# Edge attributes stay in the input's order: gated filters made in that order and gathered by edge number in the gru phase

## The chip, the cores and the metric

The kernel runs on one core of one Trainium2 chip. The metric is the device time of one execution in microseconds (us). The kernel before takes 4336.8 us, the median of 3 runs (4334.44 to 4338.79).

## The reference, cut to what matters

A graph of 50000 nodes with 128 features and 12500 directed edges (`src`, `dst`, sorted by `dst`) passes four residual layers, each behind a layer norm and a ReLU. The third layer is the one that the change touches; `edge_attr_128` has one row of 128 floats for each edge and enters nowhere else.

```python
h = jnp.maximum(_layernorm(x, axis=-1), 0.0)
x = x + _L0_gnn_ref(h, edge_index, ...)          # three mean-aggregating layers
h = jnp.maximum(_layernorm(x, axis=-1), 0.0)
x = x + _L1_gnn_ref(h, edge_weight, src, dst, ...)  # two weighted means and a gated recurrent unit
h = jnp.maximum(_layernorm(x, axis=-1), 0.0)
# _L2_gnn_ref(h, edge_attr_128, ...):
node_hidden = node_features @ W_node + b_node
gate = jax.nn.sigmoid(edge_features @ W_gate + b_gate)
filt = edge_features @ W_filt + b_filt
neighbors = jnp.take(node_hidden, edge_indices[:, 1], axis=0)
messages = gate * filt * neighbors
sums = jax.ops.segment_sum(messages, edge_indices[:, 0], num_segments=n)
# then the mean, batch norm and ReLU; the fourth layer is a sum over neighbours and two products
```

So `gate * filt` depends on the edge's attributes alone, not on any node.

## The kernel before, in words

The program is a chain of phases with a barrier behind each: setup, order, dense, keys, enter, degrees, sum0, layer, sum1, layer, sum2, join, fwd, reverse, gru, nodes, filter, last. Dense works on all 50000 nodes; most others work on 12800 slots of edges, 100 tiles of 128 partitions, in an order sorted by destination or by source. A record of each slot holds the number of its edge in the input (`R_EDGE`) and places in other tables. `gather` (L639) is an indirect DMA that POOL (GpSimd) issues, one row for each partition; SP issues the plain DMAs.

Inside a phase each engine runs a list of stages written out by hand: `timetable(slots, {...})` gives each stage a slot, and `rounds` lets each engine go through the slots in order, with several lanes (buffer sets) shifted against each other: 5 lanes in enter and reverse, 4 in gru. An engine executes its stages strictly in this order, so a stage that waits holds up all behind it. In gru the stages named in `AHEAD` are issued one round earlier.

Four phases are touched.

Order (L658): SP loads the edges' end points, then copies `edge_attr_128` in ten pieces into the third column block of the table `packed` (L714 to L716). POOL gathers for each of the 100 tiles of 125 edges the two rows of `x` (L739 to L747); SP stores them into the first two column blocks of `packed` (L720). There are ten buffers (`PAIRS`), so the gathers of the eleventh tile wait for the first store.

Enter (L1595): for each of the 100 tiles POOL gathers the edges' rows of `packed`, 3 x 128 floats, into `x` (L1614 to L1619), after the lane's earlier `x` has been normalized and stored. SP issues four DMAs for each tile: the keys (L1630), `kept` with the two node rows (L1634), `edge_rows` with the attributes in the order of slots (L1635), and the message (L1639). VectorE, ScalarE and TensorE compute a layer norm, the products of the first layer and the degrees.

Reverse (L1915): a segment sum by source over 25 sets of four tiles (gather by POOL, compare by VectorE, multiply by TensorE, keep by ScalarE, store by SP), and beside it the edge work, 50 pairs of tiles in three buffers (`EDGE_BANKS`): SP loads a pair of `edge_rows` (e load, L1964), TensorE turns it (e turn) and multiplies it with both weight matrices (e products), ScalarE copies the turned tile (e copy) and makes the gate (e tanh), VectorE makes the gated filter (e filter), SP stores it to `filter` (e store, L1968), in the order of slots. `pair_rows` (L1944) names the rows of a pair.

Gru (L2087): for each of 100 tiles POOL issues three gathers (`load0` of `into`, `load1` and `load2` of `from`) and makes two reciprocal roots (`rstd1`, `rstd2`); SP loads `into` and the tile's rows of `filter` (L2149 to L2152) and stores two results; TensorE runs the gates. VectorE's stage "own" waits for `node` of TensorE and for the filter's landing, then makes `own` and the message (L2208 to L2210).

Of the kernel before, what the change touches and what calls it, by code (L numbers as in the profile page):

```python
# [12 lines left out]
P = 128  # L13
# [644 lines left out]
def phase_order(nc, c, a, d, e):  # L658
# [10 lines left out]
    with ExitStack() as ctx:  # L669
# [34 lines left out]
        fetched, packed, attributes_packed = ([w.sem(f"{n}{i}") for i in range(PAIRS)] for n in ("fetched", "packed", "attributes"))  # L704
        packed_rows = d["packed"].rearrange("(p t) c -> p t c", t=TILES)

        with nc.Block() as block:
            @block.sync
            def _(sp):
# [4 lines left out]
                for i in range(PAIRS):  # L714
                    rows = slice(i * (N_EDGES // PAIRS), (i + 1) * (N_EDGES // PAIRS))
                    sp.dma_start(d["packed"][rows, 2 * D:3 * D], a["edge_attr_128"][rows]).then_inc(attributes_packed[i], 16)  # L716
                for t in range(TILES):
                    i, n = t % PAIRS, t // PAIRS
                    sp.wait_ge(fetched[i], 32 * (n + 1))
                    sp.dma_start(packed_rows[:, t, 0:2 * D], ends[:, i, :, :].rearrange("p u d -> p (u d)")).then_inc(packed[i], 16)  # L720
                for i in range(PAIRS):
                    sp.wait_ge(attributes_packed[i], 16)
# [872 lines left out]
def phase_enter(nc, c, d, a, g):  # L1595
# [5 lines left out]
    with ExitStack() as ctx:  # L1601
        w = Work(nc, ctx, "enter")
        x, h, hT, message = w.sb("x", [P, 3, D]), w.sb("h", [P, 2, D]), w.sb("hT", [P, 2 * P]), w.sb("message", [P, D])
# [7 lines left out]
        with nc.Block() as block:  # L1611
            @block.gpsimd
            def _(pool):
                def load(l, j):  # L1614
                    if again(j):
                        pool.wait_ge(act_done[l], count(AC, j - 1, "h"))
                        pool.wait_ge(kept[l], 32 * j)
# [6 lines left out]
            def _(sp):  # L1624
# [7 lines left out]
                def keep(l, j):  # L1632
                    sp.wait_ge(loaded[l], 16 * (j + 1))
                    sp.dma_start(tile_rows(d["kept"], AT(l, j)), x[l][:, 0:2, :]).then_inc(kept[l], 16)  # L1634
                    sp.dma_start(tile_rows(d["edge_rows"], AT(l, j)), x[l][:, 2, :]).then_inc(kept[l], 16)  # L1635
# [6 lines left out]
                for l in range(LANES):  # L1642
                    sp.wait_ge(stored[l], 16 * ROUNDS)
                    sp.wait_ge(kept[l], 32 * ROUNDS)
# [270 lines left out]
def phase_reverse(nc, c, d):  # L1915
# [5 lines left out]
    with ExitStack() as ctx:  # L1921
# [8 lines left out]
        e, eT, g, f = (v.sb(n, [P, 2, D]) for n in ("e", "eT", "g", "f"))  # L1930
# [13 lines left out]
        def pair_rows(table, q):  # L1944
            return table[2 * q * P:2 * (q + 1) * P].rearrange("(u p) d -> p u d", p=P)

        with nc.Block() as block:
            @block.sync
            def _(sp):
# [11 lines left out]
                def e_load(q, b, m):  # L1961
                    if m:
                        sp.wait_ge(turned[b], m)
                    sp.dma_start(e[b][:, :, :], pair_rows(d["edge_rows"], q)).then_inc(e_loaded[b], 16)  # L1964
# [21 lines left out]
            def _(dve):  # L1986
# [9 lines left out]
                def e_filter(q, b, m):  # L1996
                    dve.wait_ge(gated[b], m + 1)
                    if m:
                        dve.wait_ge(e_stored[b], 16 * m)
                    nc.vector.scalar_tensor_tensor(f[b][:, :, :], g[b][:, :, :], 1.0,  # L2000
                                                   e_bank[b][:, 0:512].rearrange("p (u c) -> p u c", u=2)[:, :, D:2 * D],
# [5 lines left out]
            def _(pe):  # L2007
# [9 lines left out]
                def e_turn(q, b, m):  # L2017
# [3 lines left out]
                    turn_pair(pe, c, e_bank[b], e, b).then_inc(turned[b], 1)  # L2021

                def e_products(q, b, m):
                    pe.wait_ge(copied[b], m + 1)
                    biases = c.bias3[:, B_GATE:B_FILT + 1, :].rearrange("a b d -> a (b d)")
                    pe.matmul(e_bank[b][:, 0:512], c.ones3[:, :], bc(biases, 2), start=True, stop=False)
# [460 lines left out]
```

## Time and profile before

| | us |
|---|---|
| median of 3 runs | 4336.8 |
| the profiled execution | 4335.24 |
| its span | 4333.6 |
| first and last gather of order | 69.0 to 388.1 |
| first and last gather of enter | 1643.0 to 1876.7 |
| first and last gather of reverse | 2754.9 to 2884.1 |
| gathers of gru (`from`) | 2919.9 to 3560.0 |

Over the whole span TensorE is busy for 74%, VectorE 65%, POOL 63% and ScalarE 56%, with a mean granted clock of TensorE of 0.812 of full speed. These shares are means over phases with different limits, so the profile is read phase by phase: the busy times in a stretch, the waits of each engine there, and the order in time of single instructions.

In rows of the timeline the first number is the start in us from the span's beginning and the second the duration; `128*128 128x256 f32` is the shape; brackets hold the idle time just before the instruction and what released it. POOL, DVE (VectorE), ACT (ScalarE), PE (TensorE) and PEld (its weight load) are engines; SPq is the queue of SP, whose durations are the time of issuing. A line of busy times names its stretch and length, then the busy us (and instructions) of PE, PEld, DVE, ACT and POOL, TensorE's mean granted clock as a share of full speed, the mean busy share of the 16 DMA engines, and GB/s. q1 is the DMA queue that SP fills, q0 the one that POOL's gathers use.

### The profile page before, as it was taken

The page shows a single profiled execution, that of the slowest core. Times are in us where ns is not written, and L with a number is a line of the kernel's source. Part 1 is how long each engine was busy: PE and PEld are TensorE (multiplying, and loading weights), DVE is VectorE, ACT ScalarE, POOL GpSimd, SP SyncE. Part 2 cuts the span into 40 slices and gives each one's busy share as a digit, 9 for nine tenths or more (in the row PEclk, how much of TensorE's full clock was granted, in tenths as well). Part 3 has the DMA queues.
Part 4 walks back from the last instruction along what each step waited for, and adds up shares of the span by engine and source line. Part 5 has one row for each costly group of instructions (what it writes and reads, how often), then busy time and mean ns, then how long its engine had stood idle before and what let it go on. Part 6 is the DMA issues. An engine that isn't in the chain of part 4 may idle for free. (4 is left out here: it accounts for less than half of the span.)

```text
span 4333.6 us, 73131 instructions
## 1 busy us (share of the span) xinstructions
PE 3225.8 (74%) x14725; PEld 2051.4 (47%) x14725; DVE 2822.2 (65%) x13568; ACT 2406.4 (56%) x6759; POOL 2713.1 (63%) x2628
## 2 busy tenths in 40 slices
PE   4992999999999975765757502669999994477752
PEld 2551566666666644554545402445555553233332
DVE  4991888888888856754547586326666662276742
ACT  2661999999999965652423387235666662122210
POOL 4886888888888843414426063456666665677756
PEclk8995999999999986777978756789999995555555
DMA  3332111111111127767879686663333333333332
GB/s 103 88 82 74 31 50 45 44 44 49 44 44 48 46 36 186 221 179 115 120 155 163 186 115 163 184 164 72 80 78 80 80 75 102 99 93 92 93 109 70
DMA packets 598213, 422.69 MB, mean 98 GB/s; under 512 B 143828, under 2 KB 546055, under 8 KB 598022
## 3 DMA queue, kind: packets, MB, share of 16 engines
q1 hardware_dynamic: 471478, 284.57, 23.1%
q0 software_dynamic: 73744, 110.04, 16.4%
q10 hardware_dynamic: 52800, 26.22, 2.1%
q14 instruction: 155, 1.27, 0.1%
q8 instruction: 36, 0.59, 0.1%
HBM read 243.67 MB, written 185.31 MB: 99 GB/s over the span
## 5 line engine op out<-in xcount | busy, mean ns | idle before, releaser
L1555 ACT ACTIVATE dense_h<-dense_x,dense_shift,dense_rstd 125x128 f32<-125x128 f32 x1600 | 657.9, 489 | 110.0 <-DVE dense_shift L1542 110.0
L1533 POOL TENSOR_TENSOR dense_rstd<-dense_mv,power 125x4 f32<-125x4 f32 x400 | 420.5, 1053 | 137.2 <-DVE dense_mv L1529 134.4
L639 POOL DMA_INDIRECT layer_near<-into,rec_by_dst x200 | 201.1, 1005 | 308.9 <-POOLq L65 216.1
L1523 DVE BATCH_NORM_STATS2 dense_stats<-dense_x 125x6 f32<-125x128 f32 x1600 | 348.7, 280 | 12.7 <-DMA dense_x<-x 2.4
L639 POOL DMA_INDIRECT gru_out<-from,rec_by_dst x200 | 207.2, 1036 | 178.2 <-PE gru_right L1585 154.7
L639 POOL DMA_INDIRECT order_ends<-x,order_keys x200 | 255.2, 1276 | 69.0 <-issue 60.4
L410 PE MATMUL dense_bank<-ident,dense_h 125*128 125x125 f32 x1600 | 228.6, 274 | 90.8 <-ACT dense_h L1555 89.1
L410 PEld LDWEIGHTS dense_bank<-ident,dense_h 125*128 125x128 f32 x1600 | 188.0, 143 | 150.6 <-ACT dense_h L1555 100.2
L639 POOL DMA_INDIRECT dense_near<-starts,entry x200 | 229.1, 1146 | 47.9 <-issue 44.4
L639 POOL DMA_INDIRECT filter_near<-from,rec_by_dst x200 | 208.2, 1041 | 64.1 <-issue 60.7
L447 PE MATMUL dense_bank<-dense_gT,whhT 128*128 128x500 f32 x400 | 212.3, 613 | 13.8 <-ACT dense_r L511 6.7
L1811 ACT ACTIVATE layer_hT<-layer_bank 128x256 f32<-128x256 f32 x200 | 76.8, 384 | 243.2 <-PE layer_bank L1585 242.8
L639 POOL DMA_INDIRECT join_near<-into,rec_by_dst x100 | 99.7, 997 | 167.5 <-PEq L1849 108.8
L639 POOL DMA_INDIRECT enter_x<-packed,rec_by_dst x100 | 100.0, 1000 | 160.8 <-DMA edge_rows<-enter_x 87.9
L639 POOL DMA_INDIRECT rev_msg<-reverse,rec_by_src x100 | 100.0, 1000 | 130.3 <-POOLq L65 100.1
L856 PE MATMUL order_work<-order_history,order_onloTf 128*128 128x391 f32 x400 | 178.9, 529 | 0.0
L1133 PE MATMUL fwd_bank<-fwd_msg,fwd_equal 128*128 128x128 f32 x200 | 29.7, 305 | 190.7 <-DVE fwd_equal L1120 190.7
L1529 DVE BATCH_NORM_AGGREGATE dense_mv<-dense_stats 125x2 f32<-125x9 f32 x1600 | 158.8, 161 | 17.1
L1585 PE MATMUL layer_bank<-ident,layer_s 128*128 128x128 f32 x400 | 92.3, 316 | 91.2 <-DVE layer_s L1789 90.0
L1591 PE MATMUL layer_bank<-wrT,layer_hT 128*128 128x256 f32 x400 | 136.9, 427 | 5.2 <-ACT layer_hT L1811 4.2
L823 ACT ACTIVATE order_history<-order_hist 128x391 f32<-128x391 f32 x200 | 101.2, 506 | 64.5 <-PE order_work L845 33.3
L2208 DVE TENSOR_TENSOR gru_own<-gru_right,bias 128x256 f32<-128x256 f32 x100 | 42.5, 425 | 144.4 <-PE gru_right L2290 144.4
(395 smaller groups left out, 10450.4 us busy)
## 6 DMA issues: line engine op xcount, KB each, us to landing
into<-sums ACTq DMA_DIRECT2D x100, 256.0 KB
dense_x<-x SPq DMA_DIRECT2D x100, 224.0 KB
out<-dense_y SPq DMA_DIRECT2D x100, 224.0 KB
sum_msg<-message SPq DMA_DIRECT2D x75, 256.0 KB
kept<-enter_x SPq DMA_DIRECT2D x100, 128.0 KB
message<-layer_message SPq DMA_DIRECT2D x200, 64.0 KB, 6.6
layer_x<-kept SPq DMA_DIRECT2D x100, 128.0 KB
kept<-gru_own SPq DMA_DIRECT2D x100, 128.0 KB
```

Of the source, the lines that this page charges most:

```text
L410: last = pe.transpose(bank[l][:, i * ND:(i + 1) * ND], src[l][:, i, :], c.ident[0:ND, 0:ND])
L447: pe.matmul(bank[l][:, 0:GROUP], c.whhT[:, g, :], gT[l][:, :], start=True, stop=True).then_inc(pe_done[l], 1)
L639: return pool.indirect_dma_start(out=out, out_offset=None, in_=table, in_offset=bass.IndirectOffsetOnAxis(ap=index, axis=0), bounds_check= ...
L823: nc.scalar.activation(history[l][:, :], hist[k][:, 0:NHI], ACT.Copy).then_inc(act_done[l], 1)
L856: pe.matmul(work[l][:, 0:NHI], onloTf[l][:, :], history[l][:, :], start=True, stop=False)
L1523: last = v.bn_stats(self.stats[l][:, i, 0:6], src[:, i, :])
L1529: last = v.bn_aggr(self.mv[l][:, i, :], self.stats[l][:, i, :])
L1533: return pool.tensor_tensor(self.rstd[l][:, :], self.mv[l][:, :, 1], c.power[0:self.p, 0:self.u], ALU.pow)
L1555: last = self.nc.scalar.activation(out[l][:, i, :], src[:, i, :], ACT.Relu, bias=self.shift[l][:, i:i + 1], scale=self.rstd[l][:, i:i + 1])
L1585: last = pe.transpose(out[:, i * P:(i + 1) * P], src[l][:, i, :], c.ident[:, :])
L1591: pe.matmul(bank[:, 0:2 * D], hT[:, 0:P], both, start=True, stop=True)
L1811: nc.scalar.activation(hT[l][:, :], bank[l][:, 0:2 * P], ACT.Relu).then_inc(act_done[l], 1)
```

## The change

The attributes are no longer copied into `packed`, whose rows become 2 x 128 floats; the gather of enter fetches two column blocks and its store of `edge_rows` is gone, with the table. In reverse the edge work reads `edge_attr_128` itself, in the order of the input: 50 pairs of 250 rows over 125 partitions (`ND`), two consecutive rows of 512 bytes for each partition, where a pair was 256 rows over 128 partitions. Its results go to `filter` in the same order. In gru the tile's rows of `filter` are fetched by edge number with a gather on POOL, in the slot 184 (before: 204, on SP).

```diff
@@ phase_order
-        fetched, packed, attributes_packed = ([w.sem(f"{n}{i}") for i in range(PAIRS)] for n in ("fetched", "packed", "attributes"))
+        fetched, packed = ([w.sem(f"{n}{i}") for i in range(PAIRS)] for n in ("fetched", "packed"))
...
-                for i in range(PAIRS):
-                    rows = slice(i * (N_EDGES // PAIRS), (i + 1) * (N_EDGES // PAIRS))
-                    sp.dma_start(d["packed"][rows, 2 * D:3 * D], a["edge_attr_128"][rows]).then_inc(attributes_packed[i], 16)
                 for t in range(TILES):
                     i, n = t % PAIRS, t // PAIRS
                     sp.wait_ge(fetched[i], 32 * (n + 1))
-                    sp.dma_start(packed_rows[:, t, 0:2 * D], ends[:, i, :, :].rearrange("p u d -> p (u d)")).then_inc(packed[i], 16)
+                    sp.dma_start(packed_rows[:, t, :], ends[:, i, :, :].rearrange("p u d -> p (u d)")).then_inc(packed[i], 16)
                 for i in range(PAIRS):
-                    sp.wait_ge(attributes_packed[i], 16)
                     sp.wait_ge(packed[i], 16 * TILES // PAIRS)
@@ phase_enter
-        x, h, hT, message = w.sb("x", [P, 3, D]), w.sb("h", [P, 2, D]), w.sb("hT", [P, 2 * P]), w.sb("message", [P, D])
+        x, h, hT, message = w.sb("x", [P, 2, D]), w.sb("h", [P, 2, D]), w.sb("hT", [P, 2 * P]), w.sb("message", [P, D])
...
-                        pool.wait_ge(kept[l], 32 * j)
+                        pool.wait_ge(kept[l], 16 * j)
...
                     sp.wait_ge(loaded[l], 16 * (j + 1))
-                    sp.dma_start(tile_rows(d["kept"], AT(l, j)), x[l][:, 0:2, :]).then_inc(kept[l], 16)
-                    sp.dma_start(tile_rows(d["edge_rows"], AT(l, j)), x[l][:, 2, :]).then_inc(kept[l], 16)
+                    sp.dma_start(tile_rows(d["kept"], AT(l, j)), x[l][:, :, :]).then_inc(kept[l], 16)
@@ phase_reverse
-        e, eT, g, f = (v.sb(n, [P, 2, D]) for n in ("e", "eT", "g", "f"))
+        e, g, f = (v.sb(n, [ND, 2, D]) for n in ("e", "g", "f"))
+        eT = v.sb("eT", [P, 2, ND])
...
         def pair_rows(table, q):
-            return table[2 * q * P:2 * (q + 1) * P].rearrange("(u p) d -> p u d", p=P)
+            return table[2 * q * ND:2 * (q + 1) * ND].rearrange("(p u) d -> p u d", p=ND)
...
-                    sp.dma_start(e[b][:, :, :], pair_rows(d["edge_rows"], q)).then_inc(e_loaded[b], 16)
+                    sp.dma_start(e[b][:, :, :], pair_rows(a["edge_attr_128"], q)).then_inc(e_loaded[b], 16)
...
-                    turn_pair(pe, c, e_bank[b], e, b).then_inc(turned[b], 1)
+                    for i in range(2):
+                        last = pe.transpose(e_bank[b][:, i * ND:(i + 1) * ND], e[b][:, i, :], c.ident[0:ND, 0:ND])
+                    last.then_inc(turned[b], 1)
...
-                    pe.matmul(e_bank[b][:, 0:512], c.ones3[:, :], bc(biases, 2), start=True, stop=False)
+                    pe.matmul(e_bank[b][0:ND, 0:512], c.ones3[:, 0:ND], bc(biases, 2), start=True, stop=False)
                     for i in range(2):
-                        last = pe.matmul(e_bank[b][:, i * 2 * D:(i + 1) * 2 * D], eT[b][:, i, :], c.wgf[:, :, :].rearrange("p g d -> p (g d)"),
+                        last = pe.matmul(e_bank[b][0:ND, i * 2 * D:(i + 1) * 2 * D], eT[b][:, i, :], c.wgf[:, :, :].rearrange("p g d -> p (g d)"),
                                          start=False, stop=i == 1)
...
-                    nc.scalar.activation(g[b][:, :, :], SELF(e_bank[b]), ACT.Tanh, scale=0.5).then_inc(gated[b], 1)
+                    nc.scalar.activation(g[b][:, :, :], SELF(e_bank[b][0:ND, :]), ACT.Tanh, scale=0.5).then_inc(gated[b], 1)
@@ phase_gru
-                             "rstd2": 161, "h": 165, "h5": 180, "h5 act": 196, "filt": 204, "turn h5": 212, "h5T": 220,
+                             "rstd2": 161, "h": 165, "h5": 180, "h5 act": 196, "filt": 184, "turn h5": 212, "h5T": 220,
...
+                def load_filter(l, j):
+                    if again(j):
+                        pool.wait_ge(dve_done[l], count(DV, j - 1, "message"))
+                    gather(pool, filt[l][:, 0, :], d["filter"], index_of(c.rec[BY_DST], at(l, j), R_EDGE), c.bound[N_EDGES - 1])\
+                        .then_inc(filter_loaded[l], 16)
+
-                rounds(pool, STAGES, {"load0": load(into, 0, "into", R_SRC_IN), "load1": load(out, 0, "from", R_SRC_OUT),
+                rounds(pool, STAGES, {"filt": load_filter, "load0": load(into, 0, "into", R_SRC_IN), "load1": load(out, 0, "from", R_SRC_OUT),
...
-                def load_filter(l, j):
-                    if again(j):
-                        sp.wait_ge(dve_done[l], count(DV, j - 1, "message"))
-                    sp.dma_start(filt[l][:, 0, :], tile_rows(d["filter"], at(l, j))).then_inc(filter_loaded[l], 16)
...
-                rounds(sp, STAGES, {"loads": load, "filt": load_filter, "store": store}, n_rounds, FEW, ahead=AHEAD)
+                rounds(sp, STAGES, {"loads": load, "store": store}, n_rounds, FEW, ahead=AHEAD)
@@ build
-    d["packed"] = table("packed", N_EDGES, 3 * D)
-    d["edge_rows"] = table("edge_rows", SLOTS, D)
+    d["packed"] = table("packed", N_EDGES, 2 * D)
...
-    d["filter"] = table("filter", SLOTS, D)
+    d["filter"] = table("filter", N_EDGES, D)
```

## Rows read from the trace of the kernel before

**Rows 1.** Engine busy times by stretch (us): enter, reverse, gru.
```profile
1700.00:1740.00 40.00, 28.48 (x131) 22.78 (x132) 28.16 (x163) 25.31 (x84) 16.79 (x18) 0.72 0.76 219
2800.00:2840.00 40.00, 33.33 (x164) 23.60 (x165) 13.01 (x47) 18.33 (x59) 30.55 (x32) 0.96 0.87 225
3100.00:3200.00 100.00, 100.00 (x409) 57.97 (x408) 68.68 (x347) 61.52 (x199) 67.67 (x76) 1.00 0.34 79
```

**Rows 2.** Timeline of POOL in order: start, us, operation, [idle before <-releaser].
```profile
105.29 1.27 POOL L639 DMA_INDIRECT order_ends<-x,order_keys  x1 [4.76 <-DMA packed<-order_ends]
106.86 1.27 POOL L639 DMA_INDIRECT order_ends<-x,order_keys  x1 [0.31 <-issue]
```

**Rows 3.** Timeline of SP in order: the ten attribute copies.
```profile
66.29 31.16 SPq L716 DMA_DIRECT2D packed<-edge_attr  x10
```

**Rows 4.** Line of `gather` (L639): count, min/median/max ns, first to last start.
```profile
L639 POOL DMA_INDIRECT enter_x<-packed,rec_by_dst x100: 993/998/1098, 1643.0 to 1876.7; - x100
...
L639 POOL DMA_INDIRECT rev_msg<-reverse,rec_by_src x100: 993/997/1053, 2754.9 to 2884.1; - x100
...
DMA to landing us min/median/max: 3.3/3.5/6.8
```

**Rows 5.** Waits of SP's queue from 1670 to 1870: total us, times, longest.
```profile
SPq L1639 <- ACT enter_message L1706: 0.2, 1, 0.2
```

**Rows 6.** Timeline of SP in enter: one tile's four issues.
```profile
1696.37 0.41 SPq L1630 DMA_DIRECT2D enter_keys<-key_rows  x1
...
1697.49 0.33 SPq L1635 DMA_DIRECT2D edge_rows<-enter_x  x1
1698.03 0.33 SPq L1639 DMA_DIRECT2D message<-enter_message  x1
1698.57 0.41 SPq L1630 DMA_DIRECT2D enter_keys<-key_rows  x1
```

**Rows 7.** Timeline of TensorE in reverse: first and last set's multiplies.
```profile
2765.46 0.85 PE L2014 MATMUL rev_bank<-rev_msg,rev_equal 128*128 128x128 f32 x3
...
2897.76 1.05 PE L2014 MATMUL rev_bank<-rev_msg,rev_equal 128*128 128x128 f32 x8
```

**Rows 8.** Timeline of all engines in reverse: the edge work's loop.
```profile
2877.50 0.38 PE L1585 MATMUL edges_bank<-ident,edges_e 128*128 128x128 f32 x2
...
2883.67 1.03 SPq L1964 DMA_DIRECT2D edges_e<-edge_rows  x2
...
2887.62 0.44 PE L1585 MATMUL edges_bank<-ident,edges_e 128*128 128x128 f32 x2 [0.19 <-DMA edges_e<-edge_rows]
```

**Rows 9.** Timeline of POOL in gru.
```profile
3203.59 1.00 POOL L639 DMA_INDIRECT gru_into<-into,rec_by_dst  x1 [0.30 <-issue]
3206.24 1.00 POOL L639 DMA_INDIRECT gru_out<-from,rec_by_dst  x1 [1.65 <-PE gru_right L1585]
```

**Rows 10.** Timeline in enter: one lane's buffer, from gather to gather.
```profile
1761.41 1.00 POOL L639 DMA_INDIRECT enter_x<-packed,rec_by_dst  x1 [0.98 <-DMA edge_rows<-enter_x]
...
1765.59 0.48 DVE L1523 BATCH_NORM_STATS2 enter_stats<-enter_x 128x6 f32<-128x128 f32 x2
...
1768.61 0.33 SPq L1634 DMA_DIRECT2D kept<-enter_x  x1
...
1772.69 1.00 POOL L639 DMA_INDIRECT enter_x<-packed,rec_by_dst  x1 [0.72 <-DMA edge_rows<-enter_x]
```

**Rows 11.** DMA queues from 106 to 115 (order): packets, MB, share of 16 engines.
```profile
q1 hardware_dynamic: 974, 0.96, 31.0%
q0 software_dynamic: 386, 0.32, 13.9%
```

**Rows 12.** DMA queues from 2760 to 2880 (reverse), same columns.
```profile
q1 hardware_dynamic: 37047, 19.33, 58.0%
q0 software_dynamic: 2939, 6.03, 22.8%
```

**Rows 13.** Timeline of VectorE in gru: the first reader of the filter's tile.
```profile
3209.53 0.43 DVE L2208 TENSOR_TENSOR gru_own<-gru_right,bias 128x256 f32<-128x256 f32 x1 [1.34 <-PE gru_right L2290]
```

More of the change, by code:

```diff
@@ L1643, in _ @@
                     sp.wait_ge(stored[l], 16 * ROUNDS)
-                    sp.wait_ge(kept[l], 32 * ROUNDS)
+                    sp.wait_ge(kept[l], 16 * ROUNDS)
             @block.vector
@@ L1912, with phase_reverse @@
 EDGE_BANKS = 3
-def phase_reverse(nc, c, d):
+def phase_reverse(nc, c, d, a):
     STAGES = timetable(70, {"load": 0, "e load0": 1, "e load1": 2, "e turn0": 12, "e copy0": 14, "e products0": 16, "e tanh0": 18,
@@ L2000, in e_filter @@
                     nc.vector.scalar_tensor_tensor(f[b][:, :, :], g[b][:, :, :], 1.0,
-                                                   e_bank[b][:, 0:512].rearrange("p (u c) -> p u c", u=2)[:, :, D:2 * D],
+                                                   e_bank[b][0:ND, 0:512].rearrange("p (u c) -> p u c", u=2)[:, :, D:2 * D],
                                                    ALU.add, ALU.mult).then_inc(filtered[b], 1)
@@ L2048, in e_copy @@
                         act.wait_ge(produced[b], m)
-                    nc.scalar.activation(eT[b][:, :, :], e_bank[b][:, 0:2 * P].rearrange("p (u d) -> p u d", u=2), ACT.Copy).then_inc(copied[b], 1)
+                    nc.scalar.activation(eT[b][:, :, :], e_bank[b][:, 0:2 * ND].rearrange("p (u d) -> p u d", u=2), ACT.Copy).then_inc(copied[b], 1)
                 def e_tanh(q, b, m):
@@ L2459, in build @@
             phase_sum(nc, c, d, "fwd", BY_DST, d["message"], c.inv[BY_DST][1], "into", sums)
-        phase_reverse(nc, c, d)
+        phase_reverse(nc, c, d, a)
         phase_gru(nc, c, d)
```

## The prediction

> **What bounds the kernel now.** The kernel is a chain of phases with a barrier behind each, so its time is a sum of stretches, and each stretch has its own bound. I read first the busy time of the engines in a piece of three of the four phases that the diff touches [rows 1]. In the enter phase no engine is above 0.71 of the time and the DMA engines are at 0.76. In reverse the DMA engines are at 0.87. In gru TensorE is busy for 100.00 of 100 us at the full clock (2.4 GHz). The dense phase and all sums are not touched.
>
> Then I asked in each of the four, with order as the first, what ends the waits.
>
> Order: POOL gathers the two end rows of each tile, 200 gathers of 1.27 us with a gap of 0.31, some 316 us in which it outlasts the phase's other engines, and has one wait, 4.76 us for the first landing of a packed row set [rows 2]. That store stood on SP behind the ten attribute copies, which occupy the queue from 66.29 for 31.16 us [rows 3].
>
> Enter: 100 tiles go by from 1643.0 to 1876.7, 2.36 us each [rows 4]. SP waits for 0.2 us in 200 us [rows 5]; it issues its four DMAs of a tile back to back, from 1696.37 to 1698.57 in 2.20 us [rows 6]. So SP's issue is the bound, and POOL's wait for the edge rows' landing follows from it.
>
> Reverse: multiplies of one set of four tiles begin at 2765.46 for the first set and at 2897.76 for the last, 132.3 / 24 = 5.51 us a set [rows 7]. POOL's gathers go from 2754.9 to 2884.1 [rows 4], 129.2 / 99 = 1.305 us or 5.2 a set, so they run ahead. What sets the 5.51 is the edge work, a loop over two sets: turn at 2877.50, the load of two sets later at 2883.67, its turn at 2887.62, which waited for that landing [rows 8]. That is 10.12 us for two sets, of which 3.95 are the load.
>
> Gru: POOL waits for TensorE in every tile, 1.65 us before the gather that needs "turn out" [rows 9].
>
> **The change, part by part.**
>
> Order: the ten copies leave SP, the first packed store follows its gather at once, and the gather behind it keeps the plain issue gap: 4.76 - 0.30 = -4.5 us. POOL's pace is otherwise the same.
>
> Enter: the edge store leaves SP and the gathered row goes from 1.5 KB to 1 KB. SP's tile becomes shorter by 1698.03 - 1697.49 = 0.54 us [rows 6], 2.36 - 0.54 = 1.82. What is late next is the ring of a lane's buffer [rows 10]: gather at 1761.41, its statistics (so it had landed) at 1765.59, kept store at 1768.61, the lane's next gather at 1772.69, so 11.28 us for five tiles. The stores' part, 4.08 us, loses the 0.52 by which the edge store went out after the kept store, 3.56. The gather's part, 4.18 us, loses some with a third of its bytes; gathers of 64 KB land in 3.5 us at the median [rows 4], I take 3.85. That is 7.4 us without SP's wait of 3.0. This wait can't vanish: in SP's order the message store of the tile four before stands ahead of each kept store, and that message needs its compute. With 2.7 us left for it the ring closes at 10.1 us, 2.02 a tile. The busiest engines need less, VectorE 28.16 / 16.9 = 1.66 and TensorE 1.68 us at a clock of 0.72 [rows 1]. Bounds: 1.82 (SP alone), 2.25 (the ring stays as it is). I take 2.02, as SP's wait has room today and the ring's DMAs get lighter: 100 x 0.34 = -34 us (-54 to -11).
>
> Reverse: the edge loads and stores keep their number (50 and 50) but go over 125 partitions. The trace of before has 125-row DMAs of 1 KB rows, the packed stores, and at 106 to 115 us they stand in a backlog: SP's queue q1 is then busy for 31.0% of 16 engines, which is five engines at 99%, 974 packets in 9 us [rows 11]. So such a DMA runs on five engines, 0.310 x 16 x 9 / 974 = 45.8 ns a packet, 25 packets each, 1.15 us, and the next one queues behind it. The Trainium skill (DMA: Bandwidth & Descriptors, "Why a DMA increments its semaphore by 16 and not by 1") says why: a DMA of SP's queue is split over the largest number up to 16 that divides the outer dimensions, and over the lowest-numbered engines; 125 gives 5, and with that rule loads and stores meet on the same five. The 31.0% agrees; that loads do the same no row shows.
>
> A set has two loads and two stores, 4 x 1.15 = 4.6 us on these five. The rest of q1, the sums' store of 256 KB and the keys of 128 KB, is 384 of 896 KB a set, 43% of its 58.0% today [rows 12], so 0.249 x 5.51 = 1.4 us. Together 6.0 us a set, more than the 5.51 of now. The gathers (q0, 22.8%, 1.3 us a set) run beside: in the backlog they had 13.9% while q1 lost nothing [rows 11]. Bounds: 5.51 (hidden) and 7.2 (q0 adds all of its time, 6.0 + 1.26). I take 6.2, the queue's 6.0 and a little for its gaps: 25 x 0.69 = +17 us (0 to +42). The smaller matmuls lie beside this.
>
> Gru: 100 loads leave SP, which waits there anyway, and become POOL gathers between "load0" and the next "load2". One costs 1.00 + 0.30 us and the spare is 1.65 - 0.30 = 1.35 [rows 9], so it fits with 0.05 us a tile left. Behind it on POOL stand load2 and both rstd. Its new wait, for an old message, is over long before. VectorE's "own" waits for the landing, and the statistics and gate work queue behind that. The gather can start at 3204.9, the tile's own starts at 3209.53 [rows 13], 4.6 us later; 3.5 is the median landing [rows 4]. I book 0 (bounds 0 and +22: an order-phase gather takes 1.57 with its gap [rows 2], 0.22 too much, 100 times; SP has nothing to give, so no gain).
>
> Sum against the profiled execution, 4335.2 us: -4.5 - 34 + 17 = 4313.7. The median is 1.6 above that execution, so **4315**.
>
> **Rivals.**
>
> Five engines don't bind (R1). The edge work hides its DMAs or loads take other engines; reverse stays at 5.51. For it: the loop's load is only 3.95 of 10.12 us. Against: 6.0 us of work on one queue. 4315 - 17 = 4298.
>
> Five engines bind hard (R2, slower). Reverse, all edge DMAs: if the two queues take turns on the five, and a KB costs what q1 pays in reverse, 0.58 x 16 x 120 us / 19.33 MB = 57.6 ns [rows 12], an edge DMA takes 1.475 us on five engines and a set 4 x 1.475 + 1.4 + 1.3 = 8.6 us. (8.6 - 5.51) x 25 = +77 us, 4315 - 17 + 77 = 4375. It eats the whole gain from 7.1 us a set and decides for slower from 7.4. For it: the DMA engines are at 0.87 today. Against: the backlog's full 31.0% beside gathers. The Trainium skill (same page, "Queues, rings and completion order") has an engine take turns between its queues packet by packet; by that the set would be 7.2 us and the kernel 4340. The backlog row speaks for less.
>
> POOL becomes gru's bound (R3). From 1.35 us a gather on; at 1.57 it is +22, 4337. For it: 99% of POOL's time is then planned. Against: POOL's lateness is caught by VectorE's wait of 1.34 us for TensorE before each own [rows 13].
>
> Enter stays on its ring (R4), 2.25 us a tile: the edge store was not what mattered. 4315 + 23 = 4338. For it: POOL already waits for landings; against: SP's 0.2 us of wait.
>
> **How the numbers follow.** A run of this kernel tells 0.2% (8.7 us) from no change. Forecast 0.45 (own range 4302 to 4328), R1 0.18, R2 0.12, R3 0.12, R4 0.13. Faster by over 0.2% is below 4328: 0.42 of the forecast, R1, and 0.05 of R3 and R4, 0.65. R2 and 0.02 of ends are slower, 0.14; the rest, 0.21, lies within. The range goes from 4288 (R1 with enter near SP's bound) to 4346 (R3 or R4 or both queues in turn), leaving out R2 and the sum of all good ends.
>
> **What would show it.** Order: POOL without the 4.76 us wait. Enter: three SP issues a tile and about 2.0 us between gathers; if SP then waits for messages, the ring is next. Reverse: q1 near 31% of 16 engines from edges, later turns, and POOL waiting for multiplies; the multiplies about 6.2 us apart. Gru: TensorE still at 100%, POOL's wait near 0.3 us. Wrong would be multiplies at 5.5 or beyond 7.2, enter above 2.2 a tile, or a TensorE with gaps in gru.

## The result, and the profile after

The changed kernel takes 4358.4 us (median of 6 runs, 4353.3 to 4371.8) against 4337.8 us of the kernel before in the same comparison: a ratio of 1.0052, 95% interval 1.0037 to 1.0068. It is slower by 0.5%, where 4315 us and a gain were forecast. The profiled execution is one of the longer ones: 4365.9 us, span 4364.2.

Where the time went is read from the first gather of each phase, in the profile before and after, and once more in a pair of control runs of both kernels on one chip (e12 and e13 below). Differences in us:

| stretch | profiles before, after | difference | controls | difference |
|---|---|---|---|---|
| order to dense | 337.2, 332.7 | -4.5 | 336.7, 333.4 | -3.3 |
| dense to enter (not touched) | 1236.8, 1241.1 | +4.3 | 1239.5, 1240.2 | +0.7 |
| enter to the first layer phase | 348.7, 322.2 | -26.5 | 353.0, 325.8 | -27.2 |
| layers to join (not touched) | 504.7, 512.2 | +7.5 | 527.1, 520.1 | -7.0 |
| join to reverse (not touched) | 258.5, 260.5 | +2.0 | 259.5, 262.5 | +3.0 |
| reverse to gru | 159.7, 200.4 | +40.7 | 155.1, 193.5 | +38.4 |
| gru to nodes | 692.6, 699.8 | +7.2 | 693.0, 699.6 | +6.6 |
| nodes to the end (not touched) | 726.4, 726.0 | -0.4 | 726.1, 726.6 | +0.5 |

The four touched stretches make +16.9 and +14.5 us together. The two profiled executions differ by 30.6 us (the medians by 20.6), and what is over lies in stretches that the change does not touch. The layers' stretch lies anywhere between 505 and 536 us in the profiles of this study, the kernel before included, and is scatter.

The engines' busy times in the stretches of [rows 1]:

```profile
1700.00:1740.00 40.00, 29.19 (x158) 23.48 (x156) 32.85 (x197) 29.83 (x98) 19.43 (x20) 0.83 0.71 193
2800.00:2840.00 40.00, 34.98 (x108) 24.68 (x109) 7.88 (x29) 12.62 (x39) 18.98 (x20) 0.58 0.51 145
3100.00:3200.00 100.00, 100.00 (x406) 57.63 (x406) 68.54 (x345) 60.37 (x195) 83.20 (x91) 1.00 0.32 78
```

Enter is denser on every engine. In reverse TensorE is as busy as before, with 108 instructions in place of 164, at a granted clock of 0.58 instead of 0.96. Gru looks the same but for POOL, 83 us instead of 68.

POOL in order, where [rows 2] had the wait of 4.76 us, and the lines of `gather` that answer to [rows 4]:

```profile
104.29 1.27 POOL L639 DMA_INDIRECT order_ends<-x,order_keys  x1 [0.30 <-issue]
105.87 1.27 POOL L639 DMA_INDIRECT order_ends<-x,order_keys  x1 [0.30 <-issue]
```

```profile
L639 POOL DMA_INDIRECT enter_x<-packed,rec_by_dst x100: 992/997/1097, 1643.1 to 1846.6; - x100
...
L639 POOL DMA_INDIRECT rev_msg<-reverse,rec_by_src x100: 991/997/1073, 2738.0 to 2894.9; - x100
...
L639 POOL DMA_INDIRECT gru_filt<-filter,rec_by_dst x100: 992/1009/1252, 2971.5 to 3627.2; - x100
...
DMA to landing us min/median/max: 3.2/3.5/4.7
```

The wait is gone. Enter's gathers take (1846.6 - 1643.1) / 99 = 2.056 us a tile, 2.36 before. Reverse's take 1.58 us each, 1.305 before.

One buffer of enter from gather to gather, as in [rows 10]:

```profile
1715.79 1.00 POOL L639 DMA_INDIRECT enter_x<-packed,rec_by_dst  x1 [0.77 <-DMA kept<-enter_x]
...
1720.71 0.48 DVE L1519 BATCH_NORM_STATS2 enter_stats<-enter_x 128x6 f32<-128x128 f32 x2
...
1722.49 0.36 SPq L1630 DMA_DIRECT2D kept<-enter_x  x1
...
1726.23 1.00 POOL L639 DMA_INDIRECT enter_x<-packed,rec_by_dst  x1 [0.73 <-DMA kept<-enter_x]
```

It closes in 10.44 us for five tiles: 4.92 to the statistics, 1.78 from there to the kept store, 3.74 from there to the next gather.

The DMA queues of reverse, as in [rows 12], and TensorE there: the first and the last set's multiplies, as in [rows 7], and a piece of four sets.

```profile
q1 hardware_dynamic: 19297, 14.71, 41.0%
q0 software_dynamic: 2361, 4.83, 16.4%
```

```profile
2749.92 1.50 PE L2010 MATMUL rev_bank<-rev_msg,rev_equal 128*128 128x128 f32 x6
```

```profile
2763.58 0.68 PE L2018 MATMUL edges_bank<-ident,edges_e 125*128 125x125 f32 x2 [2.98 <-DMA edges_e<-edge_attr]
2764.06 1.92 PE L2010 MATMUL rev_bank<-rev_msg,rev_equal 128*128 128x128 f32 x8
...
2772.36 1.92 PE L2010 MATMUL rev_bank<-rev_msg,rev_equal 128*128 128x128 f32 x8
...
2774.83 2.07 PE L2026 MATMUL edges_bank<-wgf,edges_eT 128*125 128x256 f32 x4
...
2780.68 1.92 PE L2010 MATMUL rev_bank<-rev_msg,rev_equal 128*128 128x128 f32 x8
...
2782.90 1.13 PE L2026 MATMUL edges_bank<-wgf,edges_eT 128*125 128x256 f32 x4
```

```profile
2921.51 1.05 PE L2010 MATMUL rev_bank<-rev_msg,rev_equal 128*128 128x128 f32 x8
```

The sets come (2921.51 - 2749.92) / 24 = 7.15 us apart. The piece shows what a slow set is. At 2763.58 TensorE has waited 2.98 us for a late load. The multiplies of 2764.06, 2772.36 and 2780.68 follow 8.3 us apart with no such wait in between, and each operation takes about twice as long: the products of 2774.83 take 2.07 us, those of 2782.90, where the clock is up again, 1.13. The busy times around that wait, and a longer stretch of both kernels (the kernel before first):

```profile
2770.00:2880.00 110.00, 92.06 (x439) 65.52 (x440) 33.38 (x120) 49.74 (x159) 84.30 (x85) 0.92 0.82 214
```

```profile
2780.00:2890.00 110.00, 91.43 (x342) 64.88 (x340) 25.25 (x91) 39.01 (x122) 63.40 (x64) 0.72 0.58 161
2754.00:2762.00 8.00, 5.93 (x27) 3.82 (x27) 3.08 (x12) 2.94 (x9) 6.17 (x7) 1.00 0.61 177
2762.00:2782.00 20.00, 17.48 (x53) 12.59 (x54) 3.35 (x12) 5.71 (x17) 15.42 (x16) 0.50 0.57 167
```

In 110 us TensorE is busy for 92 and 91 us in the two kernels, but gets 439 and 342 instructions done, at a clock of 0.92 and 0.72 of 2.4 GHz. Ahead of the fall it was busy for 5.93 of 8 us.

From the first to the last set's multiplies TensorE has the same 528 instructions in both kernels. The busy times of this stretch, and what TensorE waits for in it (total us, times, longest; the kernel before first):

```profile
2765.46:2897.76 132.30, 111.12 (x528) 78.58 (x527) 39.92 (x144) 60.29 (x192) 91.91 (x92) 0.92 0.79 208
PE edges_bank L2026 <- ACT edges_eT L2049: 16.8, 24, 1.6
PE edges_bank L1585 <- DMA edges_e<-edge_rows: 4.0, 8, 1.6
```

```profile
2749.92:2921.51 171.59, 141.51 (x528) 99.52 (x527) 39.69 (x144) 61.32 (x192) 91.16 (x91) 0.74 0.56 158
PE edges_bank L2024 <- ACT edges_eT L2047: 16.3, 24, 1.6
PE edges_bank L2018 <- DMA edges_e<-edge_attr: 13.6, 8, 3.0
```

Busy time and these two waits add up to nearly the whole stretch in each kernel. Of the 39.3 us between them, 30.4 (141.51 - 111.12) are the same instructions taking longer, and 9.6 (13.6 - 4.0) are waits for edge loads. Where a turn waits for its load, it begins 5.92 us after the load's issue (median of ten), 3.90 before. The lower clock level holds for 91 of the 172 us, before for 21 of 132. The clock falls seven times in this stretch: four falls lie in a wait for an edge load (1.57 to 2.98 us), three in or behind a wait of 1.56 us for ScalarE's copy. The kernel before has such waits for ScalarE too and falls three times, mostly for shorter, so the late loads are not the only occasion.

The 24 distances between multiplies, us:

```
before 6.3 5.0 5.1 4.7 5.7 5.0 5.0 5.4 4.7 6.9 5.2 5.2 5.5 4.7 7.0 5.1 6.7 8.2 5.3 5.7 5.1 5.1 5.4 4.5
after  6.0 8.2 8.3 8.3 7.9 5.4 8.0 8.3 8.3 7.9 8.3 5.9 7.6 8.3 6.3 5.9 6.7 8.3 5.3 6.9 8.3 6.1 6.5 4.5
```

Gru: POOL, as in [rows 9], its waits from 3000 to 3500, and VectorE's waits there (the kernel before last):

```profile
3199.86 0.99 POOL L639 DMA_INDIRECT gru_out<-from,rec_by_dst  x1 [0.30 <-issue]
...
3205.14 1.00 POOL L639 DMA_INDIRECT gru_filt<-filter,rec_by_dst  x1 [0.30 <-issue]
3206.44 1.00 POOL L639 DMA_INDIRECT gru_out<-from,rec_by_dst  x1 [0.30 <-issue]
...
3211.72 1.25 POOL L639 DMA_INDIRECT gru_filt<-filter,rec_by_dst  x1 [0.31 <-issue]
3213.27 1.00 POOL L639 DMA_INDIRECT gru_out<-from,rec_by_dst  x1 [0.30 <-issue]
```

```profile
POOL gru_out L639 <- issue: 36.5, 150, 0.3
POOL gru_into L639 <- issue: 22.9, 75, 0.3
POOL gru_filt L639 <- issue: 22.8, 75, 0.3
```

```profile
DVE gru_first_shift L1538 <- POOL gru_first_rstd L1529: 135.0, 75, 2.1
...
DVE gru_own L2207 <- PE gru_right L2289: 1.2, 4, 0.4
```

```profile
DVE gru_own L2208 <- PE gru_right L2290: 105.7, 74, 1.5
DVE gru_first_shift L1542 <- POOL gru_first_rstd L1533: 35.0, 76, 2.1
```

POOL has no wait left but its issue gaps. Its tile takes 6.58 us where the filter's gather takes 1.00 (3206.44 - 3199.86) and 6.83 (3213.27 - 3206.44) where that takes 1.25; the mean is 6.69, 6.62 before.

### The profile page after: what moved, and what is told of

It is laid out like the page before. It is cut to its first block and busy times, and to the rows that moved or that the text cites. A ratio compares the mean times of both kernels' runs of the same rounds, so it can differ in the third digit from the quotient of the medians.

```text
span 4364.2 us, 72762 instructions
## 1 busy us (share of the span) xinstructions
PE 3253.5 (75%) x14725; PEld 2072.0 (47%) x14725; DVE 2822.6 (65%) x13568; ACT 2401.8 (55%) x6759; POOL 2818.9 (65%) x2728
## 5 line engine op out<-in xcount | busy, mean ns | idle before, releaser
L639 POOL DMA_INDIRECT layer_near<-into,rec_by_dst x200 | 200.8, 1004 | 321.4 <-POOLq L65 225.0
L639 POOL DMA_INDIRECT order_ends<-x,order_keys x200 | 255.1, 1276 | 64.4 <-issue 60.6
L639 POOL DMA_INDIRECT dense_near<-starts,entry x200 | 228.7, 1144 | 47.9 <-issue 44.4
L639 POOL DMA_INDIRECT filter_near<-from,rec_by_dst x200 | 207.5, 1037 | 64.1 <-issue 60.7
L639 POOL DMA_INDIRECT gru_out<-from,rec_by_dst x200 | 206.7, 1033 | 54.9 <-issue 48.5
L639 POOL DMA_INDIRECT join_near<-into,rec_by_dst x100 | 99.7, 996 | 167.1 <-PEq L1844 107.6
L639 POOL DMA_INDIRECT rev_msg<-reverse,rec_by_src x100 | 100.3, 1003 | 159.0 <-POOLq L65 101.4
L639 POOL DMA_INDIRECT enter_x<-packed,rec_by_dst x100 | 99.9, 999 | 130.8 <-DMA kept<-enter_x 64.4
L429 PE MATMUL dense_bank<-bias,ones 3*125 3x512 bf16 x300 | 130.1, 434 | 6.7 <-ACT dense_hT L498 3.3
```

Source lines behind the costliest of these rows:

```text
L429: pe.matmul(bank[l][0:ND, 0:NU * D], c.ones3[:, 0:ND], bc(c.bias3[:, bias, :], NU), start=True, stop=False)
L639: return pool.indirect_dma_start(out=out, out_offset=None, in_=table, in_offset=bass.IndirectOffsetOnAxis(ap=index, axis=0), bounds_check= ...
```

## The experiments

All are edits of the changed kernel, except for the two controls, and all ratios are to the kernel before on the same chip. The comparisons ran on several chips (the kernel before took 4354 to 4357 us in those of e1 to e13, 4343 in that of e14 and e15), so ratios and the distance of reverse's multiplies count, not the us. The changed kernel's own multiplies scatter: 7.15 us in its first profile, 6.81 in e13, and 7.28 and 7.22 in e7 and e8, which leave reverse as it is. The edits are cut to what matters, with long arguments shortened.

**Whether the 125 partitions are the cause (e1).**

```diff
-            return table[2 * q * ND:2 * (q + 1) * ND].rearrange("(p u) d -> p u d", p=ND)
+            n = SHORT if q == SHORT_PAIR else P          # 106 in pair 24, otherwise 128
+            first = 2 * P * q - 2 * (P - SHORT) * (q > SHORT_PAIR)
+            return table[first:first + 2 * n].rearrange("(p u) d -> p u d", p=n), n
```

> The changed kernel, but the edge work takes 256 rows over 128 partitions (48 pairs, and one of 212 rows over 106), still in the input's order and as 1 KB rows. Theory A (DMAs over 125 partitions run on five engines and land late, TensorE waits for them and its clock falls to the lower level): loads land in about 4.2 us instead of 5.9, multiplies 5.5 us apart instead of 7.15, some 40 us less, about 4318 us. Theory B (the five engines are filled by the edge DMAs): the same. Rival C (the input's order, the 1 KB rows or reading an input table cost it): multiplies stay at 7.1, about 4358 us.

4340.8 us, ratio 0.9956 (0.9943 to 0.9970), so 0.96% less than the changed kernel's 1.0052. Multiplies 5.31 us apart, no set above 7.5. The loads land in 3.8 us at the median, and the turns that wait for one begin 4.55 us after its issue (5.92 in the changed kernel).

```profile
2790.00:2900.00 110.00, 84.87 (x431) 59.80 (x430) 32.65 (x119) 50.13 (x161) 73.93 (x75) 0.97 0.77 211
```

Order, row size and table are the changed kernel's; rival C falls.

**Loads or stores alone (e2, e3).**

```diff
-                    sp.dma_start(e[b][:, :, :], pair_rows(a["edge_attr_128"], q)).then_inc(e_loaded[b], 16)
+                    for lo, hi in ((0, SPLIT), (SPLIT, ND)):     # 112, 13; e3: the same in e_store
+                        sp.dma_start(e[b][lo:hi, :, :], pair_rows(a["edge_attr_128"], q)[lo:hi]).then_inc(e_loaded[b], 16)
```

> The changed kernel with each edge load as two DMAs, of 112 and of 13 partitions; the edge stores stay as they are. Theory A: what counts is when a load lands, so loads at about 4.2 us bring the multiplies to 5.5 to 5.9 us and the kernel to about 4322 us. Theory B: the five engines keep the stores alone, about half of their work, so also 5.5; this run tells A and B apart together with the next.

> The changed kernel with each edge store as two DMAs, of 112 and of 13 partitions; the edge loads stay on 125. Theory A: a load still has to go over five engines, so it lands later than 4.2 us (about 5), and TensorE still waits and loses its clock in many sets: multiplies 6.2 to 7 us apart, 4335 to 4355 us. Theory B: the five engines lose half of their edge work, multiplies 5.5 us apart, about 4318 us.

e2: ratio 1.0021 (1.0007 to 1.0035), multiplies 6.32 us apart, 7 sets above 7.5. e3: 1.0046 (1.0031 to 1.0061), 6.86 us, 8 sets. e3's multiplies came as A had it and against B, but 6.86 us and 1.0046 are not told apart from the changed kernel (6.81 to 7.28 us, 1.0045 and 1.0052): stores alone show no gain. e2 missed both: the multiplies are closer, but slow sets remain. Each has one more issue for SP in a pair, a DMA of 13 rows; how much of the rest is due to those was not tried.

**Cover the landing, leave the DMAs (e4).**

```diff
+        e = [v.one(f"e{i}", [ND, 2, D]) for i in range(2 * EDGE_BANKS)]
...
                 def e_load(q, b, m):
+                    if q < 2:
+                        e_load_one(q)
+                    if q + 2 < EDGE_PAIRS:
+                        e_load_one(q + 2)
```

> The changed kernel with six buffers for loaded edge rows instead of three and each load issued one set earlier; all edge DMAs stay on 125 partitions. Theory A: the late landing is covered, TensorE has no wait for it and keeps the upper clock, multiplies 5.5 to 6.0 us apart, 4318 to 4330 us. Theory B: the same bytes go through the same five engines, so the multiplies stay at 6.6 to 7.2 us, 4345 to 4358 us, and the loads land later still.

Ratio 0.9984 (0.9974 to 0.9995), multiplies 5.90 us apart, 2 sets above 7.5. The queues and VectorE's longest wait (window 2770 to 2880):

```profile
q1 hardware_dynamic: 21039, 15.97, 47.1%
q0 software_dynamic: 2585, 5.32, 19.7%
```

```profile
DVE edges_f L2004 <- DMA filter<-edges_f: 42.8, 19, 3.4
```

Theory B had 6.6 us at least. VectorE now waits for the stores' landing, 42.8 us of 110, but little of it reaches TensorE. Between the first and the last set's multiplies TensorE is busy for 118.5 of 141.6 us and waits 16.7 for ScalarE and 3.5 for loads. So its own work, at a mean clock of 0.88, takes most of the 5.90 us. The two slow sets are at 0.50; the other 22 come 5.67 us apart, some of them 4.8. That the edge DMAs set the time is not shown here.

**Fill TensorE's gaps (e5, e14, e15).** Ahead of each wait for an edge load TensorE gets added products, into a bank that is overwritten: in e5 two bias products of three rows (bf16, 512 columns), in e14 one of 128 rows (f32, 256 columns), in e15 those of e5 on top of e1, where no load is late.

```diff
+                    for i in range(2):                                                   # e5, e15
+                        pe.matmul(e_bank[b][0:ND, 0:512], c.ones3[:, 0:ND], bc(biases, 2), start=True, stop=True)
...
+                    pe.matmul(e_bank[b][:, 0:2 * D], c.ident[:, :], wgf, start=True, stop=True)   # e14
                     pe.wait_ge(e_loaded[b], 16 * (m + 1))
```

> The changed kernel with two more bias products (bf16, 512 columns) that TensorE makes ahead of each wait for an edge load, into a bank that the turned tile overwrites; the DMAs stay as they are. They add work to TensorE, four products of some 0.2 us a set. Theory A: TensorE has shorter gaps, keeps the upper clock in more sets, and the multiplies come 5.8 to 6.4 us apart instead of 7.15, about 4332 us on the changed kernel's 4358. If the clock is only a by-product and the DMAs set the time (theory B), they stay at 7.1 us or more, 4358 us or above.

> The changed kernel with one added product ahead of each wait for an edge load, of 128 rows and 256 columns in f32 (about the time of the two added bias products of the earlier run, which have three rows). TensorE's own work becomes about 6.0 us a set at the upper level and 10.5 at the lower. Theory G (gaps by late loads send the clock down): the gaps are filled, the upper level holds mostly, multiplies 6.0 to 6.8 us apart. Theory H (the three-row products held it down, in the earlier run): upper level here too. Theory L (added work of either kind makes TensorE fall behind and stay at the lower level): 10 us or more, as in the earlier run.

> The kernel with edge rows over 128 partitions, whose loads land early and whose clock is at 0.97, with the two added bias products of three rows ahead of each load's wait. Theory G: loads land early and TensorE has fewer gaps than without them, so the upper level holds, multiplies 5.8 to 6.2 us apart. Theory H (three-row products by themselves keep the clock at the lower level): clock 0.5, multiplies 10.5 to 10.8 us apart as in the earlier run, though no load is late. Theory L: also the lower level.

e5: ratio 1.025 (1.0231 to 1.027), multiplies 10.7 us apart. e14: 1.0005 (0.9996 to 1.0015), 6.28 us. e15: 1.0177 (1.0159 to 1.0194), 9.31 us. Busy times in e5, e14 and e15, in this order:

```profile
2790.00:2900.00 110.00, 105.30 (x266) 57.60 (x266) 17.00 (x60) 27.32 (x84) 42.02 (x42) 0.50 0.42 109
```

```profile
2780.00:2890.00 110.00, 90.82 (x456) 66.06 (x454) 28.46 (x103) 45.43 (x139) 68.06 (x68) 1.00 0.65 186
```

```profile
2780.00:2890.00 110.00, 104.35 (x298) 54.81 (x296) 18.47 (x68) 30.08 (x92) 52.44 (x54) 0.56 0.47 128
```

e5 was far off: TensorE is busy for 105 of 110 us at the lower level (1.2 GHz), and its own work is the set's time. e14 fills the same gaps for about the same time and holds the upper level (2.4 GHz) throughout. With this added work the ratio is 1.0005, where the changed kernel has 1.0052 and 1.0045. TensorE is busy for 90.82 of 110 us there; from the first to the last multiplies it waits 13.9 us for ScalarE and 12.1 for loads. e15 has the lower level where no load is late, though not from the start: the phase's first 27 us have the upper level, with three sets 6.0 us apart, and the fall comes behind a wait of 0.88 us for ScalarE. So e14 came as G and H had it, e5 and e15 mostly as H had it, and L falls, as one kind of added work keeps the upper level. The two fillers differ in rows, type, columns and number, so that the three rows are what counts is not shown.

**Less work for TensorE (e11).**

```diff
-                    pe.matmul(e_bank[b][0:ND, 0:512], c.ones3[:, 0:ND], bc(biases, 2), start=True, stop=False)
```

> The changed kernel without the bias product of the edge work (two of 0.68 us a set at the lower clock); it leaves out the biases of gate and filter. Theory A (where TensorE has the lower clock its own work is the set's time): the slow sets go from 8.3 to 7.0 us, and with fewer of them or as many as before the multiplies come 5.8 to 6.5 us apart. Theory B (the DMAs over five engines set the time and TensorE's clock only follows): 7.1 us as before, since no DMA changes.

Ratio 1.0016 (1.0006 to 1.0025), multiplies 6.39 us apart, 5 sets above 7.5. Busy times, and TensorE's wait for the loads (window 2770 to 2880; 10.8 us from 2760 to 2880 in the changed kernel):

```profile
2790.00:2900.00 110.00, 72.27 (x329) 55.42 (x327) 28.26 (x102) 41.86 (x135) 75.92 (x77) 0.84 0.66 183
```

```profile
PE edges_bank L2018 <- DMA edges_e<-edge_attr: 23.1, 15, 3.1
```

No DMA is changed, and the set is 0.76 us shorter than in the first profile of the changed kernel, 0.42 shorter than in e13 on the same chip: TensorE's work is in the path, which speaks for A. TensorE now waits longer for the loads, 23.1 us in 110.

**Gru: POOL or the landing (e7, e8).** e7 makes both reciprocal roots of a tile in one operation of POOL; e8 gives the filter's load back to SP, as 128 consecutive rows, and leaves out the choice by edge number.

```diff
-                    norm2.power(pool, c, l).then_inc(rstd2_made[l], 1)
+                        pool.tensor_tensor(rstds[l][:, :], mvs[l][:, :, 1], c.power[0:P, 0:4], ALU.pow).then_inc(rstd_made[l], 1)
```

```diff
+                    rows = d["filter"][t * 124:t * 124 + P] if isinstance(t, int) else d["filter"][bass.ds(t * 124, P)]
+                    sp.dma_start(filt[l][:, 0, :], rows).then_inc(filter_loaded[l], 16)
```

> The changed kernel with the two reciprocal roots of a gru tile made by POOL in one operation over 4 columns instead of two over 2. Theory P (POOL became the bound of gru with the added gather): POOL's tile of 6.69 us gets some 0.36 shorter (1.05 us for the 4-column operation of dense against 0.73 + 0.69), TensorE is the bound again and a tile takes 6.62 us, 7 us less in all. Rival (the late landing of the filter's rows or something else than POOL's time makes the tile 6.69 us): stays at 6.69 us.

> The changed kernel with the filter's rows in gru read by SP as one plain DMA for each tile in the slot that it had before (204), 128 consecutive rows and not those of the tile's edges: it leaves out the gather by edge number. Theory P: POOL waits for TensorE again, a tile takes 6.62 us, 7 us less than the changed kernel. Rival (the landing or VectorE's wait costs it): 6.69 us.

Both bring a tile to 6.625 us, and gru to nodes to 694.8 and 692.4 us (699.8 in the changed kernel). POOL waits for TensorE again in both; e8 first, then e7's operation:

```profile
POOL gru_out L639 <- PE gru_right L1581: 121.6, 74, 1.7
```

```profile
3199.95 1.03 POOL L2140 TENSOR_TENSOR gru_rstds<-gru_mvs,power 128x4 f32<-128x4 f32 x1 [0.49 <-DVE gru_mvs L1525]
```

Theory P holds. The ratios of the whole kernels are 1.0052 (1.0035 to 1.0069) in e7 and 1.0039 (1.0026 to 1.0053) in e8: reverse scatters by as much as these 7 us (its stretch took 204.5 and 202.5 us here).

**The mends together (e9, e10).** e9 is e1 with e7; e10 adds e4's buffers.

> Both mends together: edge work in 256 rows over 128 partitions, and one operation for the two roots of a gru tile. By theories A and P: multiplies 5.3 us apart, a gru tile 6.62 us, enter at 2.06 to 2.08 us a tile; about 23 us under the kernel before (ratio 0.994 to 0.995). If the gains do not add, 0.9956 as with the first alone.

> The edge work over 128 partitions, each edge load one set earlier into six buffers, and one operation for the two roots of a gru tile. If the loads' landing still costs TensorE time over 16 engines (in the run with 128 partitions it waited for them for some 15 us in 110), the multiplies go from 5.3 to about 5.0 us, where TensorE's own work at the upper clock is 4.9; 7 us less than that run, ratio to the kernel before about 0.993. If the landing was covered already: 5.3 us and 0.9955.

e9: 0.9965 (0.9953 to 0.9977), multiplies 5.41 us apart; not told apart from e1. e10: 0.9951 (0.9938 to 0.9965), multiplies 5.11 us apart, 4332.3 us against 4354.5. It has the lowest ratio here, about 22 us under the kernel before, but is not told apart from e1 and e9. It came short of 0.993. The 15 us that the expectation took for waits for loads in e1 are waits for ScalarE's copies (15.3 us from 2770 to 2880); those for loads are 4.3, so there was less to cover.

```profile
2770.00:2880.00 110.00, 92.85 (x470) 67.57 (x469) 35.22 (x127) 53.01 (x173) 84.40 (x85) 0.95 0.83 225
```

**Controls (e12 the kernel before, e13 the changed kernel).**

> The kernel before, for its phases on this chip: reverse 5.5 us a set, gru 6.62 us a tile, enter 2.36 us a tile. If the stretch from the first gather of the two layers to that of join is about 525 us here as in the experiments (505 in the first profile of this kernel), the chip and not the change makes that stretch longer.

> The changed kernel on the chip of the experiments: ratio 1.004 to 1.007 to the kernel before, multiplies of reverse 6.9 to 7.4 us apart with about half of the sets at 8.3 us, gru 6.69 us a tile, enter 2.06 to 2.1 us a tile.

e12, one run of 4362.4 us: enter 2.39, reverse 5.32, gru 6.625 us, and 527.1 us from the layers to join, so it is not the change that makes that stretch longer; whether the chip does was not shown. e13: ratio 1.0045 (1.0029 to 1.0060), enter 2.10, gru 6.69, multiplies 6.81 us apart with 8 sets above 7.5, a little better than expected.

Reverse in all runs; the clock is that of 110 us within the phase:

| run | multiplies, us | sets above 7.5, of 24 | clock | ratio |
|---|---|---|---|---|
| before; e12 | 5.51; 5.32 | 1; 0 | 0.92; 0.92 | 1 |
| changed; e13 | 7.15; 6.81 | 13; 8 | 0.72; 0.80 | 1.0052; 1.0045 |
| e1, 128 partitions | 5.31 | 0 | 0.97 | 0.9956 |
| e2, loads split | 6.32 | 7 | 0.82 | 1.0021 |
| e3, stores split | 6.86 | 8 | 0.77 | 1.0046 |
| e4, loads ahead | 5.90 | 2 | 0.86 | 0.9984 |
| e5, three-row filler | 10.7 | 24 | 0.50 | 1.025 |
| e14, 128-row filler | 6.28 | 1 | 1.00 | 1.0005 |
| e15, 128 partitions, three-row filler | 9.31 | 19 | 0.56 | 1.0177 |
| e7; e8, reverse unchanged | 7.28; 7.22 | 14; 10 | 0.69; 0.74 | 1.0052; 1.0039 |
| e9, 128 partitions and e7 | 5.41 | 0 | 0.94 | 0.9965 |
| e11, no bias product | 6.39 | 5 | 0.84 | 1.0016 |
| e10, all mends | 5.11 | 1 | 0.95 | 0.9951 |

## Why the prediction went wrong, step by step

**Order**, -4.5: the wait went, the stretch gave -4.5 and -3.3.

**Enter**, 2.02 us a tile, -34: it takes 2.056, and 2.10 against 2.39 in the controls. The ring became the bound: POOL waits for the kept store, 60.6 us between 1670 and 1870, and SP, with 0.2 us there before, waits 22.9 for messages, the sign named for it. That the ring's total is close is in part luck. In the buffer shown the gather's part is 4.92 us (3.85 booked) and SP's wait 1.78 (2.7 booked), two errors that cancel; the stores' part is 3.74 (3.56). The loop gave 99 x 0.304 = -30; the stretch gave -26.5, as 3.7 us were lost between the last gather and the first layer phase (115.0 before, 118.7 after), which was not followed. R4 did not come.

**Reverse**, 6.2 us a set, +17: this is the step that failed, at "The smaller matmuls lie beside this." It put TensorE at nothing. It rests on a reading of the kernel before that fails too, that the edge work's loop with its load's landing sets the 5.51: the wait in [rows 8] is 0.19 us, and from the first to the last multiplies TensorE waits 4.0 of 132.3 us for loads, is busy for 111.12 and waits 16.8 for ScalarE. So TensorE's own work with its waits for ScalarE was the bound already. With the change the loads land late, TensorE waits for them, its clock falls for longer, and at 1.2 GHz its own work takes 8.3 us a set, with 0.47 us for ScalarE in it. Of the 39.3 us of 24 x 1.64, 30.4 are its own work at the lower clock and 9.6 the waits for loads. Counted by sets it is much the same: 13 of the 24 take 8.16 us at the mean and the others 5.96, so 13 x 2.20 = 28.6 us come from the slow ones and 24 x (5.96 - 5.51) = 10.8 from the rest. e14 takes the slow sets away and leaves the DMAs. It gives back 24 x (7.15 - 6.28) = 20.9 us (12.7 against e13), the time of its own added products already paid. The row that spoke for this stood in [rows 1]: TensorE busy for 33.33 of 40 us at a clock of 0.96, so with 0.9 us to spare in a set (6.67 / 40 x 5.51), and that only as long as the clock stays up.

That the edge DMAs by themselves take the booked 6.0 us of a set no run shows. e4's 5.90 and e14's 6.28 are near the 6.0 and 6.2, but in both TensorE is busy for over four fifths of the time, at a lower clock in e4 and with added products in e14. This nearness is luck. What five engines did is shown by e1: over 128 partitions the loads land earlier and the set takes 5.31 us.

The sign named for it also missed. q1 was to stand near 31% from edges; it has 41.0%, of which the sums and keys take 0.249 x 5.51 / 7.15 = 19.2%, so 21.8% are edges. That is 70% of five engines, 89% with the rest's even share. In e4 it is 47.1%, of which 23.3% are sums and keys: 23.8 x 16 / 5 = 76% of five engines, with the even share 99%. These are estimates from the prediction's shares, without the gathers on q0. With them agrees the rule of the Trainium skill (DMA: Bandwidth & Descriptors, "Why a DMA increments its semaphore by 16 and not by 1"), five engines for 125 partitions. The other rule of the Trainium skill (same page, "Queues, rings and completion order"), turns packet by packet between queues, was to make a set of 7.2 us. The 7.15 only looks like it, since e4 has the same bytes on both queues in 5.90. Two other signs came: later turns, and POOL waits for the multiplies, 31.1 us.

R1's 5.51 is out by the result and by e13, as five engines cost the set its time by late loads. R2's 8.6 us is out by e4 and e14; the sets of 8.3 are another mechanism.

**Gru**, 0 (0 to +22): +7.2, within the bounds and by R3's mechanism, POOL as the bound. The spare of 0.05 us a tile was there (6.58 with a gather of 1.00), but 41 of the filter's 100 gathers take 1.21 to 1.25 (6.83 with 1.25). R3's counter-argument fell: VectorE's wait ahead of "own" (105.7 us, now 1.2) did not absorb POOL's lateness, it only moved to the shift that needs POOL's root, 35.0 to 135.0 us. TensorE at 100.00 of 100 us in both profiles hides this; the 409 and 406 instructions beside it tell it.

**The sum**: -4.5 - 26.5 + 40.7 + 7.2 = +16.9 in place of -21.5. Reverse has 24 of these 38 us, enter 8, gru 7.

## What to carry to other kernels

Where TensorE is busy for most of a stretch (33 of 40 us here), price it at both clock levels before calling it covered: the late loads led to sets bound by TensorE at the lower level, and that cost more than the loads' lateness itself. Count the engines that a tile's DMA runs on before giving up 128 partitions for a number that divides the rows: the same rows as 48 pairs over 128 partitions and one short pair took 5.31 us a set, no more than before. Read the instructions done beside a busy time, since a stretched engine stays at 100%.

## What the runs showed of the hardware

Unexpected was that work put into TensorE's gaps could lower its clock. Two bf16 products of three rows ahead of each wait left it at 0.50 with 105 of 110 us busy, and at 0.56 where no load was late (0.97 without them), while one f32 product of 128 rows held it at 1.00, over nine waits of 1.08 to 1.61 us. The Trainium skill (TensorE: Matmul & The Clock Gate, "HAM oscillation — how this bites in real kernels") describes a loop in which TensorE waits for a DMA in each round and starts each round at the lower clock; the changed kernel's wait of 2.98 us ahead of a stretch at 0.50 agrees. e5 and e15 differ from it, as the level was low there without such waits. Why the one kind of product keeps it low and the other up was not tried further.

Also unexpected: gathers of equal shape on POOL took 1.00 or 1.25 us in a steady pattern in gru. It does not belong to the filter's table: in e7 only 5 of its 100 gathers take over 1.15 us, and 23 of the 200 from `from` do, none in the changed kernel. What makes the difference was not tried.
